# A gated block with 16 routed experts: gathers of experts' rows paced by TensorE's chunks, and 20 products for 24 in an expert's last chunk

### Which function is being tuned?

```python
# x: (4, 512, 512); H = 512, I = 352, E = 16, K = 2, IS = 704, CAPACITY = 256; all fp32
x = x + tanh(g_xattn) * xattn(layernorm(x), guw, dw)     # int8-style quantised products, one per batch
x = x + tanh(g_ffn) * ffn(layernorm(x), ...)

def ffn(hidden, gate_w, w_gate, w_up, w_down, ws_gate, ws_up, ws_down):
    scores = softmax(x @ gate_w.T); topk_w, topk_idx = top_k(scores, 2)
    buf = rows of x, sorted by expert, 256 places each            # (E, 256, H)
    g = silu(einsum('ech,ehi->eci', buf, w_gate))
    u = einsum('ech,ehi->eci', buf, w_up)
    expert_out = einsum('eci,eih->ech', g * u, w_down)
    y = sum over k of topk_w[..., k] * expert_out[row of the token's k-th expert]
    sh = (silu(x @ ws_gate) * (x @ ws_up)) @ ws_down
    return y + sh
```

### What was edited?

Two things. Each pair of gathers now waits until TensorE has ended one more chunk of the tail (`ex_gu`). And the last 96 columns of gate and up weights are repacked. One block `wa` has 128 columns: the 96 of gate and the last 32 of up. The block `wb` has the high parts of the other 64 columns of up beside their low parts, so that one product with the tokens' high parts does both; the products with the tokens' low parts take its first half alone. This makes 12 + 8 = 20 products for 24. The up sums then lie in three places of PSUM; ScalarE copies two of them to SBUF and VectorE adds the third. The place of some buffers moves, and VectorE splits the second half of the weights before the tokens.

```diff
             def gather_rows(b, k):
                 for j in range(J):
+                    pool.wait_ge(ex_gu, M * E + J * b + j)
                     for n in range(2):
                         pool.indirect_dma_start(got[k][:, j, n, :], None, eo_dram,
...
+    OWN, REST = 2 * P, I - 2 * P
+    PAIR = P - REST
+    FOLDED = REST - PAIR
...
             def weights_gu(e, k, q):   # ScalarE
-                act.activation(w_hi[q][:], raw_gu[q][:], ACT.Copy).then_inc(ex_whi, 1)
+                act.activation(w_hi[q][:], raw_gu[q][:, :, :, 0:OWN], ACT.Copy)
+                act.activation(wa_hi[q][:, :, 0:REST], raw_gu[q][:, 0, :, OWN:I], ACT.Copy)
+                act.activation(wa_hi[q][:, :, REST:P], raw_gu[q][:, 1, :, OWN + FOLDED:I], ACT.Copy)
+                act.activation(wb[q][:, :, 0:FOLDED], raw_gu[q][:, 1, :, OWN:OWN + FOLDED], ACT.Copy).then_inc(ex_whi, 1)
...
             def hidden(e, q, m, first):   # ScalarE
                 act.wait_ge(ex_gu, n + 1)
+                if m == M - 1:
+                    act.activation(ex_up[FOLDED:REST, :], ps_gu[REST:P, (q + m) % 2, 0:CAP], ACT.Copy)
+                    act.activation(ex_up[0:FOLDED, :], ps_gu[FOLDED:P, (q + m) % 2, CAP:2 * CAP], ACT.Copy)
...
             def weights_gu(e, q, g):   # VectorE
-                dve.tensor_tensor(w_lo[q][:, g], raw_gu[q][:, g], w_hi[q][:, g].bitcast(F32),
-                                  ALU.subtract).then_inc(ex_wlo, 1)
+                dve.tensor_tensor(w_lo[q][:, g], raw_gu[q][:, g, :, 0:OWN], w_hi[q][:, g].bitcast(F32), ALU.subtract)
+                if g == 0:
+                    dve.tensor_tensor(wa_lo[q][:, :, 0:REST], raw_gu[q][:, 0, :, OWN:I], wa_hi[q][:, :, 0:REST].bitcast(F32),
+                                      ALU.subtract).then_inc(ex_wlo, 1)
+                else:
+                    dve.tensor_tensor(wa_lo[q][:, :, REST:P], raw_gu[q][:, 1, :, OWN + FOLDED:I], wa_hi[q][:, :, REST:P].bitcast(F32),
+                                      ALU.subtract)
+                    dve.tensor_tensor(wb[q][:, :, FOLDED:P], raw_gu[q][:, 1, :, OWN:OWN + FOLDED], wb[q][:, :, 0:FOLDED].bitcast(F32),
+                                      ALU.subtract).then_inc(ex_wlo, 1)
...
             def hidden(e, q, m):   # VectorE
-                dve.tensor_tensor(ex_hid[0:k, (q + m) % 2, :], ex_silu[0:k, (q + m) % 2, :],
-                                  ps_gu[0:k, (q + m) % 2, CAP:2 * CAP], ALU.mult).then_inc(ex_h, 1)
+                up = ps_gu[0:k, (q + m) % 2, CAP:2 * CAP]
+                if m == M - 1:
+                    dve.tensor_tensor(ex_up[0:FOLDED, :], ex_up[0:FOLDED, :], up[0:FOLDED], ALU.add).then_inc(ex_added, 1)
+                    dve.wait_ge(ex_added, e + 1)
+                    up = ex_up[0:REST, :]
+                dve.tensor_tensor(ex_hid[0:k, (q + m) % 2, :], ex_silu[0:k, (q + m) % 2, :], up, ALU.mult).then_inc(ex_h, 1)
...
                 hidden(e, q, 1)
+                weights_gu(e + 1, 1 - q, 1)
                 tokens(e + 1, 1 - q)
-                weights_gu(e + 1, 1 - q, 1)
                 hidden(e, q, 2)
...
             def fill_gu(n, u, q, xq, k, m):   # TensorE
+                if m < M - 1:
...
+                else:
                     for c in range(C):
+                        three(ps_gu[:, u, 0:CAP], wa_hi[q][:, c, :], wa_lo[q][:, c, :], ex_xhi[xq][:, c, :], ex_xlo[xq][:, c, :],
+                              c == 0, c == C - 1)
+                    folded = ps_gu[:, u, CAP:2 * CAP]
+                    for c in range(C):
+                        last = pe.matmul(folded, wb[q][:, c, :], ex_xhi[xq][:, c, :], start=(c == 0), stop=(c == C - 1))
+                        if c < C - 1:
+                            pe.matmul(folded[0:FOLDED], wb[q][:, c, 0:FOLDED], ex_xlo[xq][:, c, :], start=False, stop=False)
+                        if c == C - 2:
+                            pe.matmul(folded[0:FOLDED], wb[q][:, C - 1, 0:FOLDED], ex_xlo[xq][:, C - 1, :], start=False, stop=False)
```

More of the change, by code:

```diff
@@ L154, in flamingo_block @@
     cur = [region]
-    raw_gu, raw_d, w_hi, w_lo, wd_hi, wd_lo, ex_xhi, ex_xlo, eo, xg = ([None, None] for _ in range(10))
-    w_hi[0] = place(cur, "w_hi0", [P, 2, C, I], R32)
-    xg[1] = place(cur, "xg1", [P, HALF, D])
+    raw_gu, raw_d, w_hi, w_lo, wa_hi, wa_lo, wb, wd_hi, wd_lo, ex_xhi, ex_xlo, eo, xg = ([None, None] for _ in range(13))
+    w_hi[0] = place(cur, "w_hi0", [P, 2, C, 2 * P], R32)
+    wa_hi[0] = place(cur, "wa_hi0", [P, C, P], R32)
+    wb[0] = place(cur, "wb0", [P, C, P], R32)
     raw0 = cur[0]
@@ L161, in flamingo_block @@
     raw_d[0] = place(cur, "raw_d0", [P, M, D])
-    w_lo[0] = place(cur, "w_lo0", [P, 2, C, I], R32)
+    xg[1] = place(cur, "xg1", [P, HALF, D])
+    w_lo[0] = place(cur, "w_lo0", [P, 2, C, 2 * P], R32)
+    wa_lo[0] = place(cur, "wa_lo0", [P, C, P], R32)
     wd_hi[0] = place(cur, "wd_hi0", [P, M, D], R32)
@@ L172, in flamingo_block @@
     raw_d[1] = place(cur, "raw_d1", [P, M, D])
-    w_hi[1] = place(cur, "w_hi1", [P, 2, C, I], R32)
-    w_lo[1] = place(cur, "w_lo1", [P, 2, C, I], R32)
+    w_hi[1] = place(cur, "w_hi1", [P, 2, C, 2 * P], R32)
+    wa_hi[1] = place(cur, "wa_hi1", [P, C, P], R32)
+    wb[1] = place(cur, "wb1", [P, C, P], R32)
+    w_lo[1] = place(cur, "w_lo1", [P, 2, C, 2 * P], R32)
+    wa_lo[1] = place(cur, "wa_lo1", [P, C, P], R32)
     wd_hi[1] = place(cur, "wd_hi1", [P, M, D], R32)
@@ L183, in flamingo_block @@
     ex_hid = place(cur, "ex_hid", [P, 2, CAP])
+    ex_up = place(cur, "ex_up", [P, CAP])
     eo0 = cur[0]
@@ L187, in flamingo_block @@
     got = [place([at], f"got{k}", [P, J, 2, D]) for k, at in enumerate((eo0, raw0, raw1))]
+    OWN, REST = 2 * P, I - 2 * P
+    PAIR = P - REST
+    FOLDED = REST - PAIR
+    assert 2 * FOLDED == P
     A_W0, A_X0, A_W, A_X, A_RS, A_S, A_QX, A_STEP, A_QW, A_H, A_UNITS = 0, 4, 6, 7, 8, 9, 10, 12, 13, 15, 13
@@ L257, in flamingo_block @@
         eo_out = [sem("eo_out0"), sem("eo_out1")]
+        ex_added = sem("ex_added")
         col_done, ex_xt, ex_xh, ex_x = sem("col_done"), sem("ex_xt"), sem("ex_xh"), sem("ex_x")
@@ L2366, in fill_gu @@
             def fill_gu(n, u, q, xq, k, m):
-                for g in range(2):
-                    for c in range(C):
-                        i = slice(m * P, m * P + k)
-                        last = three(ps_gu[0:k, u, g * CAP:(g + 1) * CAP], w_hi[q][:, g, c, i], w_lo[q][:, g, c, i],
-                                     ex_xhi[xq][:, c, :], ex_xlo[xq][:, c, :], c == 0, c == C - 1)
+                if m < M - 1:
+                    for g in range(2):
+                        for c in range(C):
+                            i = slice(m * P, m * P + k)
+                            last = three(ps_gu[0:k, u, g * CAP:(g + 1) * CAP], w_hi[q][:, g, c, i], w_lo[q][:, g, c, i],
+                                         ex_xhi[xq][:, c, :], ex_xlo[xq][:, c, :], c == 0, c == C - 1)
+                else:
+                    for c in range(C):
+                        three(ps_gu[:, u, 0:CAP], wa_hi[q][:, c, :], wa_lo[q][:, c, :], ex_xhi[xq][:, c, :], ex_xlo[xq][:, c, :],
+                              c == 0, c == C - 1)
+                    folded = ps_gu[:, u, CAP:2 * CAP]
+                    for c in range(C):
+                        last = pe.matmul(folded, wb[q][:, c, :], ex_xhi[xq][:, c, :], start=(c == 0), stop=(c == C - 1))
[3 more added lines that the diff above has]
+                            pe.matmul(folded[0:FOLDED], wb[q][:, C - 1, 0:FOLDED], ex_xlo[xq][:, C - 1, :], start=False, stop=False)
                 last.then_inc(ex_gu, 1)
```

### What did one profiled run look like?

How to read it: one execution, slowest core, us unless ns; L and a number is a source line. 1 busy time by engine, 2 the same in 40 slices (tenths; PEclk the granted TensorE clock), 3 DMA queues, 4 the chain that set the end, 5 groups by cost and what they waited for, 6 DMA issues and landing times.

```text
span 605.1 us, 10166 instructions
## 1 busy us (share of the span) xinstructions
PE 554.5 (92%) x3855; PEld 471.5 (78%) x3863; DVE 412.9 (68%) x752; ACT 311.2 (51%) x472; POOL 166.8 (28%) x187
## 2 busy tenths in 40 slices
PE   7878879999999999999899999999999999729996
PEld 4435439777877888788799999999999999719895
DVE  4668999997998767774856656666656656105485
ACT  2285975777278354336465566665565565101211
POOL 2335782520231021032223322222222003740500
PEclk9998999999999999999999999999999999958998
DMA  7930130121010040319567766667777664750622
GB/s 270 382 97 2 36 139 1 36 70 70 2 35 1 1 166 1 118 38 352 170 201 230 265 225 226 212 223 252 247 248 243 233 219 122 205 159 36 209 98 77
DMA packets 45891, 89.52 MB, mean 148 GB/s; under 512 B 4304, under 2 KB 24784, under 8 KB 44832
## 3 DMA queue, kind: packets, MB, share of 16 engines
q1 hardware_dynamic: 40736, 72.26, 35.3%
q0 software_dynamic: 5120, 16.78, 9.1%
HBM read 72.25 MB, written 16.78 MB: 147 GB/s over the span
## 4 chain that ended last, share of the span: by engine, by line
PE 64%; DVE 20%; ACT 6%; issue 6%; POOL 3%; another core or an unknown queue 1%; DVEq 0%; ACTq 0%; POOLq 0%
PE ps_gu L1816 12%; PE ps_gu L1818 11%; PE ps_gu L1817 11%; PE ps_d L1816 6%; PE ps_d L1818 6%; PE ps_d L1817 6%; PE ps_a L2070 3%; PE ps_gu L1858 2%; POOL w L473 2%; PE ps_d L1837 1%; DVE bn_b L1071 1%; ACT y L742 1%; DVE x L1293 1%; DVE w_max_a L1200 1%; PE ps_a L1931 1%
## 5 line engine op out<-in xcount | busy, mean ns | idle before, releaser
L1816 PE MATMUL ps_gu<-ex_xhi,w_hi 128*128 128x256 f32 (+1 forms) x528 | 151.8, 287 | 5.5 <-issue 4.0
L1817 PE MATMUL ps_gu<-ex_xlo,w_hi 128*128 128x256 f32 (+1 forms) x528 | 149.7, 284 | 6.4 <-issue 6.4
L1818 PE MATMUL ps_gu<-ex_xhi,w_lo 128*128 128x256 f32 (+1 forms) x528 | 149.3, 283 | 1.6 <-issue 1.5
L1816 PEld LDWEIGHTS ps_gu<-ex_xhi,w_hi 128*128 128x128 f32 (+1 forms) x528 | 95.9, 182 | 9.7 <-issue 7.7
L1817 PEld LDWEIGHTS ps_gu<-ex_xlo,w_hi 128*128 128x128 f32 (+1 forms) x528 | 95.8, 181 | 7.1 <-issue 5.6
L1818 PEld LDWEIGHTS ps_gu<-ex_xhi,w_lo 128*128 128x128 f32 (+1 forms) x528 | 96.1, 182 | 4.9 <-issue 4.7
L974 ACT ACTIVATE ex_silu<-ps_gu 128x256 f32<-128x256 f32 (+1 forms) x66 | 24.8, 376 | 99.7 <-PE ps_gu L1818 69.2
L1816 PE MATMUL ps_gu<-xt_hi,sw_hi 128*128 128x256 f32 x220 | 64.7, 294 | 1.4 <-DVE sh_hid L1396 1.4
L1681 DVE TENSOR_TENSOR ex_hid<-ex_silu,ps_gu 128x256 f32<-128x256 f32 (+1 forms) x66 | 27.6, 418 | 53.9 <-ACT ex_silu L974 53.3
L1817 PE MATMUL ps_gu<-xt_lo,sw_hi 128*128 128x256 f32 x220 | 62.1, 282 | 0.0
L1818 PE MATMUL ps_gu<-xt_hi,sw_lo 128*128 128x256 f32 x220 | 62.1, 282 | 0.0
(11 more groups left out here) (233 smaller groups left out, 1123.4 us busy)
## 6 DMA issues: line engine op xcount, KB each, us to landing
raw_gu<-in_L_ffn_w_gate SPq DMA_DIRECT2D x16, 704.0 KB
raw_gu<-in_L_ffn_w_up SPq DMA_DIRECT2D x16, 704.0 KB
raw_d<-in_L_ffn_w_down SPq DMA_DIRECT2D x16, 512.0 KB
expert_out_scratch<-eo SPq DMA_DIRECT2D x16, 512.0 KB
w<-in_fside_BxS2xS SPq DMA_DIRECT2D x4, 1024.0 KB, 5.3
x2n_scratch<-y SPq DMA_DIRECT2D x4, 1024.0 KB, 3.9
x<-in_x SPq DMA_DIRECT2D x1, 3072.0 KB, 16.7
raw_d<-in_L_ffn_w_down SPq DMA_DIRECT2D x16, 192.0 KB
```

The lines of the kernel that those rows point to most:

```text
L1816: pe.matmul(dst, a_hi, b_hi, start=start, stop=False)
L1817: pe.matmul(dst, a_hi, b_lo, start=False, stop=False)
L1818: return pe.matmul(dst, a_lo, b_hi, start=False, stop=stop)
```

### How long did it take before?

| | before |
|---|---|
| median of 3 runs | 604.43 us (604.15 to 605.62) |
| profiled execution, its own time | 607.08 us |
| its span in the profile | 605.1 us |
| TensorE busy | 554.5 us (92%), 3855 products |
| VectorE busy | 412.9 us (68%) |
| ScalarE busy | 311.2 us (51%) |
| gathers of experts' rows (L570) | 32, from 507.9 to 570.1 us |
| split of up and gate weights, high part (L781) | 18, 2544 ns each |
| split of up and gate weights, low part (L1424) | 36, 1618 ns each |

### Did it help?

New time over old: 0.9708, so faster.

The changed kernel takes 587.8 us (median of 4 runs, 586.68 to 589.57), beside 605.02 us for the kernel before (median of 4 runs): a ratio of 0.9708 with a 95% interval of 0.9681 to 0.9735, so about 17 us faster. The profiled execution took 589.57 us, and its span is 587.8 us.

A forecast was written before the change was run, and what follows sets the result against it. The prediction took TensorE to bound the kernel from the expert loop on, with a stall in the tail. From 604.4 us it took 15 for pacing the gathers and 7 for packing, giving 582 us, range 573 to 594.

The forecast's parts named there:

- What bounds the kernel: From the expert loop on TensorE bounds the kernel; in the tail, 520 to 560 us, about 20 us are lost.
- Gathers back to back stop the engines: In the tail, GpSimd issuing gathers back to back leaves TensorE in gaps, then running slowly: about 20 us lost.
- the engines lack instructions while they stand: In the tail's stall, the gathers' traffic was read as starving the engines of instructions; no size of its own.
- The pacing leaves holes between the pairs: In the tail, pacing the gathers leaves holes, so most of the stall and lost clock returns: 15 of 20 us.
- two gathers a chunk halve their rate: In the tail, two gathers per chunk of some 4.2 us halve the gathers' rate and leave holes.
- The packing's 7 us: Over 22 passes, packing removes 4 of an expert's 72 up products, for a net gain of about 7 us.
- not by 0.35: In each of 16 loop passes, packing was counted to gain 0.35 us.
- 0.9 us to spare: Between the next expert's low half of first hidden rows and its down products; some 1.5 us added, 0.5 returned, just fits.
- The 1.2 us that the sum took off: Behind the very last chunk, the longer chain was counted to cost 1.2 us.
- The sum: Whole kernel: 604.4 less 15 for pacing and 7 for packing gives 582 us, range 573 to 594.

### Why was the prediction right, and where its sum was not?

The main cause is the pacing of the gathers. With the pacing as the only change the kernel took 585.64 us where the kernel before took 607.24 on the same chip, and the full change, at 587.8 beside 605.02, has no more to show than that.

- **What bounds the kernel: right.** TensorE is busy without a gap through the loop, and the loss lay in the tail (TensorE's last six passes, over the shared expert, while the gathers bring the routed rows back), where it ended 144 products in 40 us. Five tail passes took 87.04 us, 21.8 more than undisturbed ones; the prediction had read about 20 from the rows.
- **Gathers back to back stop the engines: right, and the length of the burst decides.** With the same gathers and the same code, but each pair held two chunks longer, TensorE's stand was gone, TensorE was busy for all of the 40 us from 520 us on, the five passes took 63.18 us, and the kernel took 582.72 us. That the engines lack instructions while they stand, as the prediction had it, wasn't shown. The traces show ScalarE held up for 20.2 us with its products ended, VectorE waiting for it, and TensorE ending a product or two at a time in the middle of a chunk, where it waits for no other engine. They go on about when the gathers pause: before, the gathers' packets end at 541 us and ScalarE goes on at 542.5; after, TensorE, ScalarE and GpSimd go on from 525.8 to 526.1.
- **The pacing leaves holes between the pairs: only half right.** The prediction counted 15 of 20 us for it, and in the full change the tail's loss fell by 15.4, from 21.8 to 6.4 us. That the two sizes agree is in part luck, as the pacing alone left only 0.9 us of loss. And the step "two gathers a chunk halve their rate" fails at the start. The gathers could begin only at 508.36 us, when the chunks of the first pairs had long ended, so 12 of them still went out back to back, 1.25 us apart. What ended this burst was not the count of chunks: the 13th gather's chunk had ended by 521.2 us, and GpSimd, held up as ScalarE was, went on at 526.1. ScalarE's next copy came 4.7 us late, TensorE ran dry, and its clock was then at the lower level, 1.2 GHz (0.50 of 2.4), from 528 to 534 us.
- **The packing's 7 us: this term failed.** Up to the tail's first pass the packing brought 0.2 us in the full change (1.6 in another run of the same code up to there), and beside the pacing it brought nothing in all. Three things take it back. A loop pass fell by 0.19 us and not by 0.35: TensorE does save 0.44, as a run without the two copies and the add showed (13.16 us a pass instead of 13.41), but with them the chain on ScalarE and VectorE is 1.0 us longer, there were 0.9 us to spare, and the next expert's first down products wait. Second, the first experts, which the sum left out, start later: by the first SiLU of expert 2 the changed kernel is 3.5 us behind (2.1 with the packing alone). 1.7 us of it are that the first products of an expert wait 3.0 us for VectorE's split where they waited 1.3 (below). The two copies and the add weigh here too: without them the kernel is 0.7 us ahead at that place. Third, in the tail a shorter chunk brings TensorE 1.2 us sooner to the rows that hang on the SiLU held up, and the two copies and the add bring these rows 1.0 us later: with the pacing alone the tail lost 0.9 us, with packing and pacing 6.4. The 1.2 us that the sum took off for the longer chain behind the last chunk came out as 0.4.
- **The sum.** 582 us was forecast and 587.8 measured, within 573 to 594. Two errors partly cancel: the pacing by itself is worth 21.6 us and was put at 15, the packing was put at 7 and on top of the pacing is worth nothing (the profiled span is 584.6 us with the pacing alone, 587.8 with both). That the number came so near owes something to this. With the pairs held two chunks longer, where nothing stands, the packing may be worth about 2 us: 2.1 us of products in the five passes and 0.2 before them, less 0.4 behind. This is an estimate from the spans, as no run has that pacing without the packing.

The waits of TensorE in the first passes (270 to 312 us), one row of the kernel before and two of the kernel after; the columns are the sum, the times and the longest:

```profile
PE ps_gu L1816 <- DVE w_lo L1424: 1.3, 1, 1.3
```

```profile
PE ps_gu L1846 <- DVE wb L1450: 3.0, 1, 3.0
PE ps_d L1846 <- DVE ex_hlo L1714: 2.1, 2, 1.8
```

The clock's part agrees with the Trainium skill, TensorE: Matmul & The Clock Gate, section "What's actually happening", which says that the clock is set by how busy the array has been and has two levels: it stood at 1.00 until TensorE had run dry, fell to 0.50 at 528 us, and rose again in the stretch from 534 us (0.81), when TensorE had been busy for some time. With the pacing alone, where TensorE was busy for 19.78 of the 20 us from 520 us on, it stayed at 1.00 up to 580 us.

### What carries over to other kernels?

A queue of gathers can stop engines that never touch its data, and a busy share says nothing of it: look for stretches where several engines stand at once with "issue" or "remote" as the releaser, and see what starts and ends with them. A pacing by progress holds nothing back if the progress has already been made when the work may start; count from where the queue begins, as the two chunks more did, for 6.3 us of the span. And where packing shortens TensorE's work by fractions of a microsecond, sum up the chain that the unpacking lengthens against the time to spare at the wait it feeds, and do so for the first passes too.

### What did the runs show of the hardware that was not expected?

- The rate of bytes alone does not stop the engines. Between 480 and 500 us the DMA engines move 242 GB/s in the kernel before and TensorE has no gap; in the stand they move 211. In the first stretch it is the loads of the hardware queue, in the stand it is the gathers. In the stretch from 270 to 285 us, ahead of the loop's passes and so in code that runs once, the DMA engines move 314 GB/s and TensorE is busy for 14.45 of 15 us:

```profile
270.00:285.00 15.00, 14.45 (x92) 12.14 (x91) 7.76 (x11) 9.18 (x13) 5.37 (x5) 1.00 0.94 314
```

- The queues of the kernel before from 520 to 541 us (packets, MB, share of the DMA engines) hold the gathers and nothing else, no load of instructions either, and the gathers' packets end at 541 us, shortly before the engines go on:

```profile
DMA packets 1353, 4.42 MB, mean 211 GB/s; under 512 B 273, under 2 KB 273, under 8 KB 1353
## 3 DMA queue, kind: packets, MB, share of 16 engines
q0 software_dynamic: 1353, 4.42, 71.3%
```

  The packets of the queues for instructions are no help: one comes at 513 us and the next after 550.5, and TensorE ends 23 products from 544 to 550 us before it. This neither shows nor rules out that instructions were wanting. That only the signals between engines came late would explain ScalarE and GpSimd, but not TensorE's gaps in the middle of a chunk. So what held the engines back isn't seen in the trace. The Trainium skill, DMA: Bandwidth & Descriptors, section "Queues, rings and completion order", says that a DMA engine takes turns between the queues, a packet at a time; by that rule a backlog in the gathers' queue would not hold up another queue until it has drained. In the stand only one queue has packets, so this trace can't show the turns, and which of the engines' needs waited stays open.
- How many gathers in a row do harm is no fixed number. With the pairs held two chunks longer 8 in a row at 508 us cost nothing; in the kernel before the last 8 in a row, from 561.2 us, beside stores of the result, go with a SiLU that starts at 572.83 us, 3.4 us after its products had ended:

```profile
572.83 0.38 ACT L974 ACTIVATE ex_silu<-ps_gu 96x256 f32<-96x256 f32 x1 [4.76 <-remote]
```

- A short stand costs more than its own time. In the kernel after products of the same 256 columns start 0.21 us apart from 532 us on, at the lower clock, where they started 0.12 us apart at 519 us, at the full one.
